# First stage of a graph-attention layer: er's product before the last y tile, kx in halves, Vs^T block sums singly, closing reductions moved

### Which function is being tuned?

```python
# B, N, T, F, K = 16, 1024, 12, 16, 3; x is (B, N, T, F); xh = layer-norm of x over N
xp = transpose(xh, (0, 1, 3, 2))
lhs_t = einsum('bnft,n->btf', xp, U1) @ U2
rhs_t = einsum('f,bnft->bnt', U3, xp)
E = softmax(einsum('tu,buv->btv', Ve, sigmoid(einsum('btn,bnu->btu', lhs_t, rhs_t) + be)), axis=1)
x_tat = einsum('bnft,btu->bnfu', xp, E)
lhs_s = einsum('bnft,t->bnf', x_tat, W1) @ W2
rhs_s = einsum('f,bnft->btn', W3, x_tat)
S = softmax(einsum('nm,bmv->bnv', Vs, sigmoid(einsum('bnt,btm->bnm', lhs_s, rhs_s) + bs)), axis=1)
rhs_c = einsum('kij,bij,bift->kbjft', cheb, S, x_tat)
x = x + relu(einsum('kbjft,kfo->bjot', rhs_c, Theta))
# then, on tokens: t = t + (dense layer + top-2 of 10 rank-4 adapters)(layer-norm(t))
```

### What does the change do?

In the first stage: er's product is issued ahead of the last y tile, not behind it. kx is made, rounded and subtracted in two halves, and the first y tile waits for each half by itself. lr's low parts move ahead of y tile 5 and between it and the Vs^T part. The block sums T1 to T4 stand singly: T1 at the start of a step, T2 or T4 behind the copy of rg, T3 at the end; the block parts come in the order B11, B21, B22, T4 and T3, T1, T2. The rows of cheb and W are taken from step 0 or 1 on, so that the last ones are done in step 15 and not in the drain, and the reduction across partitions that closes the stage is issued by GpSimd ahead of its low parts of the drain. SyncE's bs loads stand between the stores of y tiles, cheb loads end one step earlier, and the first x is loaded behind ua and ident. In the second stage the five closing operations of the layer-norm's moments move from the batch's last tile behind the next low parts on GpSimd.

```diff
@@ -128,13 +127,23 @@
             link(nc.gpsimd.tensor_tensor(sd[:, :], sd[:, :], sq1[:, :], ALU.add))
...
-            if j == NT - 1:
...
-                link(nc.gpsimd.tensor_tensor(stat[:, 1], sdd[:, :], sq1[:, :], ALU.subtract))
+        def stat_close(pool, s_stat, base, stored):
+            n = [base + stat_at[NT - 1] + 4]
...
+            wait(pool, *stored)
+            link(nc.gpsimd.tensor_tensor(stat[:, 0], ref[:, :], sd[:, :], ALU.add))
+            link(nc.gpsimd.tensor_tensor(stat[:, 1], sdd[:, :], sq1[:, :], ALU.subtract))
...
@@ -237,14 +246,18 @@
                     return (vstage[:, t, 0:HN], vstage[:, t + VT, 0:HN], vstage[:, t + VT, HN:N], vstage[:, t, HN:N],
                             vtmp[:, 0], vtmp[:, 1], vstage[:, t + VT, 0:HN])[f]
+                V_ORDER = (V_B11, V_B21, V_B22, V_T3, V_T1, V_T2)
                 def v_now(i):
                     if not isinstance(i, int) or i < V0 or i > V0 + 2 * VT:
                         return []
                     t, u = divmod(i - V0, 2)
-                    parts = [(t - 1, V_T4)] if u == 0 and t else []
-                    return parts + ([(t, 3 * u + f) for f in range(3)] if t < VT else [])
+                    parts = [(t, f) for f in V_ORDER[3 * u:3 * u + 3]] if t < VT else 3 * [None]
+                    return parts + ([(t - 1, V_T4)] if u == 0 and t else [])
+                v_at = {part: n for n, part in enumerate(p for i in range(V0, V0 + 2 * VT + 1) for p in v_now(i) if p)}
                 def batch_steps(eng, step):
...
                 with nc.Block() as block:
                     @block.sync
                     def _(sp):
-                        sp.dma_start(xf[:, 0], x_b[0]).then_inc(s_x[0], 16)
                         sp.dma_start(ua[:, :, :], a["ua"].rearrange("(t p) c -> p t c", p=P)).then_inc(s["c0"], 16)
                         sp.dma_start(ident[:, :], a["ident"]).then_inc(s["c0"], 16)
+                        sp.dma_start(xf[:, 0], x_b[0]).then_inc(s_x[0], 16)
                         for dst, src in ((lrm, "lrm"), (sel_t, "sel_t"), (sel_u3, "sel_u3"), (sel_f, "sel_f"),
...
                         def load_cheb(k, d):
-                            sp.dma_start(cring[:, k], cheb_t[d, k]).then_inc(s_ck[k], 16)
-                        for k in range(K):
-                            load_cheb(k, 1)
+                            sp.dma_start(cring[:, k], cheb_t[(d + 1) % NT, k]).then_inc(s_ck[k], 16)
+                        for k in (0, 2, 1):
+                            load_cheb(k, 0)
...
@@ -284,11 +297,6 @@
                             sp.wait_ge(s_lrpad, 1)
                             sp.dma_start(lr[0:48, :, :], lr_d[0]).then_inc(s_lr, 16)
-                        def second_pair():
-                            for i in range(2):
-                                sp.wait_ge(s_z, 2 + 2 * i)
-                                sp.dma_start(bst[:, i], a["bs"][2 + i]).then_inc(s_bs[i], 16)
                         def step(i, par, p, load, d=0):
                             if load:
                                 sp.wait_ge(s["q"], i + 1)
@@ -298,25 +306,22 @@
                                 for t in range(NT):
                                     sp.wait_ge(s["yl"], 8 * p + t + 1)
                                     sp.dma_start(y_d[p, :, t], yt[:, t % 4, :, :]).then_inc(s_yst[t % 4], 16)
-                                    if t == 6:
+                                    if i is None and t in (2, 5):
+                                        sp.wait_ge(s_z, 2 if t == 2 else 4)
+                                        sp.dma_start(bst[:, t // 3], a["bs"][2 + t // 3]).then_inc(s_bs[t // 3], 16)
+                                    if t == (6 if i is None else 7):
                                         sp.wait_ge(s["lrl"], 2 * p + 2)
                                         for g in range(2):
                                             sp.dma_start(lr_d[p, :, g], lrt[64 * g:64 * g + 48, :]).then_inc(s["lrst"], 16)
-                            if not (isinstance(d, int) and d == 0):
-                                after = 0 if isinstance(d, int) and d == NT - 1 else d + 1
-                                wait(sp, s["chmax"], 3 * d - 2 + 2 * par)
+                            if i is not None and d < NT - 1:
+                                sp.wait_ge(s["chmax"], 3 * d + 1 + 2 * par)
                                 for k in ((0,), (2, 1))[par]:
-                                    load_cheb(k, after)
-                        step(0, 0, None, True)
-                        step(1, 1, 0, True)
-                        with sp.Fori(1, B // 2 - 1) as d:
-                            step(2 * d, 0, 2 * d - 1, True, d)
-                            step(2 * d + 1, 1, 2 * d, True, d)
-                        step(B - 2, 0, B - 3, False, NT - 1)
-                        first_pair()
-                        step(B - 1, 1, B - 2, False, NT - 1)
-                        second_pair()
+                                    load_cheb(k, d + 1)
+                        for i in range(B):
+                            if i == B - 1:
+                                first_pair()
+                            step(i, i % 2, i - 1 if i else None, i < B - 2, i // 2)
                         step(None, 0, B - 1, False)
                         sp.wait_ge(s["lrst"], 32 * B)
                         for h in range(4):
...
-                            pool.wait_ge(s["wmax"], d)
-                            pool.dma_start(wstage[:, :], a["wt"].rearrange("(t p) o -> t p o", p=P)[d + 1]).then_inc(s["w"], 16)
-                        for d in range(1, B // 2 - 1):
+                            t = (d + 1) % NT
+                            wait(pool, s["wmax"], d)
+                            pool.dma_start(wstage[:, :], a["wt"][t * P:(t + 1) * P, :]).then_inc(s["w"], 16)
+                        load_w(1)
+                        for d in range(1, B // 2):
                             for par in range(2):
                                 if 2 * d + par == V0 - 1:
                                     all_reduce_vs()
                                 x_low(2 * d + par, par)
-                            load_w(d)
-                        x_low(B - 2, 0)
-                        pool.wait_ge(s["wmax"], NT - 1)
-                        pool.dma_start(wstage[:, :], a["wt"][0:P, :]).then_inc(s["w"], 16)
-                        x_low(B - 1, 1)
+                                if par == 0 and d < NT - 1:
+                                    load_w(d + 1)
+                        pool.wait_ge(s["aC"], 4)
+                        nc.gpsimd.partition_all_reduce(am_all[:, CHEB:9], amax[:, CHEB:9], P, ABSMAX).then_inc(s["allC"], 1)
                         def low(f, src):
                             pool.wait_ge(s_hi, f + 1)
@@ -392,8 +398,6 @@
                         nc.gpsimd.tensor_tensor(z[:, 0, 1], z[:, 0, 1], z[:, 0, 0], ALU.subtract).then_inc(s_comb, 1)
                         low(A_S2, z[:, 0, 0])
                         low(A_S1, zs[:, :])
-                        pool.wait_ge(s["aC"], 4)
-                        nc.gpsimd.partition_all_reduce(am_all[:, CHEB:9], amax[:, CHEB:9], P, ABSMAX).then_inc(s["allC"], 1)
...
@@ -518,23 +520,29 @@
                             wait(dve, s["kll"], p)
                             for h in range(2):
-                                nc.vector.tensor_scalar(klf[:, h, 0:48], w2r[:, :], er[:, h, 12:13], None, ALU.mult).then_inc(s["klf"], 1)
-                            nc.vector.tensor_scalar(klf[:, :, 64:112].rearrange("p h (g u) -> p h g u", g=4),
-                                                    er[:, :, 0:12].unsqueeze(2).broadcast_to([HC, 2, 4, T]),
-                                                    w3r[:, 0:1], None, ALU.mult).then_inc(s["klf"], 1)
-                            wait(dve, s["kh"], p)
-                            wait(dve, s["kl"], p)
-                            for h in range(2):
+                                nc.vector.scalar_tensor_tensor(klf[:, h, 0:48], w2r[:, :], 1.0, er[:, h, 12:13].broadcast_to([HC, 48]),
+                                                               ALU.mult, ALU.mult).then_inc(s["klf"], 1)
+                                nc.vector.scalar_tensor_tensor(klf[:, h, 64:112].rearrange("p (g u) -> p g u", g=4),
+                                                               er[:, h, 0:12].unsqueeze(1).broadcast_to([HC, 4, T]), 1.0,
+                                                               w3r[:, 0:1].unsqueeze(2).broadcast_to([HC, 4, T]),
+                                                               ALU.mult, ALU.mult).then_inc(s["klf"], 1)
+                            wait(dve, s["kh"], 2 * p)
+                            wait(dve, s["kl"], 2 * p)
+                            def base_factor(h):
                                 nc.vector.tensor_tensor(kf[:, h], er[:, h, 0:12].unsqueeze(1).unsqueeze(3).broadcast_to([HC, K, T, F]),
```

(136 more changed lines are left out.)

21 lines of the change are left out of this document (11 added, 10 removed).

### What does the profiler show before the change?

The page is one execution under the profiler, slowest core; times in us unless marked ns, Lnnn a source line. Parts: engine busy times, 40 slices in busy tenths (PEclk is TensorE's granted clock), DMA queues, the critical chain, the costliest instruction groups (busy, mean ns, idle before and its releaser), DMA issues. The chain is left out here.

```text
span 2862.7 us, 56446 instructions
## 1 busy us (share of the span) xinstructions
PE 2750.9 (96%) x21448; PEld 1894.2 (66%) x21448; DVE 2072.4 (72%) x3331; ACT 1495.5 (52%) x2081; POOL 1802.1 (63%) x1533
## 2 busy tenths in 40 slices
PE   8989879999999999999999999999999999959999
PEld 6766646676667676667676667676667666635665
DVE  5788857777777777777777777777777767768552
ACT  5677745555555555555555555555555555532221
POOL 2333335777776777767777767777767777725553
PEclk9999999999999999999999999999999999979999
DMA  5555565554545545554545455555545455453331
GB/s 201 190 193 174 183 204 170 151 170 143 185 132 184 173 139 180 152 173 140 183 131 187 134 186 160 160 167 154 176 140 179 141 171 151 128 159 94 100 94 51
DMA packets 571681, 449.44 MB, mean 157 GB/s; under 512 B 25046, under 2 KB 514646, under 8 KB 571422
## 3 DMA queue, kind: packets, MB, share of 16 engines
q1 hardware_dynamic: 569102, 437.20, 49.5%
q0 software_dynamic: 2320, 8.76, 0.9%
HBM read 376.67 MB, written 69.21 MB: 156 GB/s over the span
## 5 line engine op out<-in xcount | busy, mean ns | idle before, releaser
L1405 PE MATMUL p_l<-vt_split,sig 128*128 128x512 f16 x5376 | 1213.7, 379 | 11.5 <-PEq L260 11.5
L1405 PEld LDWEIGHTS p_l<-vt_split,sig 128*128 128x128 f16 x5376 | 517.1, 98 | 573.5 <-issue 14.0
L1103 POOL TENSOR_TENSOR sig<-z,sig 128x512 f16<-128x512 f32 x381 | 544.1, 1449 | 514.0 <-ACT sig L1300 499.7
L1427 PE MATMUL p_d<-y_split,p_split 128*128 128x192 f16 x9216 | 794.6, 246 | 8.0 <-DVE p_split L1183 8.0
L1427 PEld LDWEIGHTS p_d<-y_split,p_split 128*128 128x128 f16 x9216 | 765.9, 98 | 25.1 <-DVE p_split L1183 9.0
L1179 DVE SCALAR_TENSOR_TENSOR p_k<-cheb_tile,fac,p_c 128x1024 f32<-128x1024 f32 x384 | 479.1, 1275 | 318.4 <-PE p_c L1414 314.1
L1183 DVE TENSOR_TENSOR p_split<-p_k,p_split 128x1024 f16<-128x1024 f32 x384 | 592.8, 1544 | 3.4 <-ACT p_split L1310 3.4
L1310 ACT ACTIVATE p_split<-p_k 128x1024 f16<-128x1024 f32 x384 | 404.3, 1053 | 256.9 <-DVE p_k L1179 248.3
L1288 ACT ACTIVATE z<-z 128x1024 f32<-128x1024 f32 x126 | 132.2, 1049 | 351.3 <-DVE z L1170 351.3
L1300 ACT ACTIVATE sig<-z 128x512 f16<-128x512 f32 x381 | 218.0, 619 | 93.1 <-POOL z L1114 81.4
L1840 PE MATMUL p_o<-z_split,w_split 128*128 128x384 f16 x1536 | 258.7, 326 | 0.0
(11 more groups left out here) (231 smaller groups left out, 3212.6 us busy)
## 6 DMA issues: line engine op xcount, KB each, us to landing
cheb_tile<-in_cheb SPq DMA_DIRECT2D x384, 512.0 KB, 4.9
bs_tile<-in_bs SPq DMA_DIRECT2D x128, 512.0 KB, 3.4
y_scratch<-yt SPq DMA_DIRECT2D x128, 288.0 KB, 2.2
y_split<-y_scratch SPq DMA_DIRECT2D x128, 288.0 KB, 5.3
xf<-in_x SPq DMA_DIRECT2D x16, 768.0 KB, 6.0
cheb_rows<-in_cheb SPq DMA_DIRECT2D x24, 512.0 KB, 4.5
x_res<-in_x SPq DMA_DIRECT2D x128, 96.0 KB, 2.1
x_scratch<-hold SPq DMA_DIRECT2D x128, 96.0 KB, 1.7
```

The costliest lines, as they stand in the source:

```text
L1103: nc.gpsimd.tensor_tensor(sig[:, par, f, 1], src, sig[:, par, f, 0], ALU.subtract).then_inc(s_lo, 1)
L1405: last = nc.tensor.matmul(p_l[:, bank], sig[:, par, f, w, t * P:(t + 1) * P], vt[:, v, x, t], start=(start and t == 0 and w == 0 and x == ...
L1427: last = nc.tensor.matmul(p_d[:, j % 2, 0:C], pkx[:, w, k, t], yx[:, bp, t, m, k * C:(k + 1) * C], start=(t == 0 and k == 0 and w == 0 and ...
```

### How long did it take before?

| | |
|---|---|
| time, median of 3 runs | 2867.61 us (2866.09 to 2873.79) |
| profiled execution, time / span | 2864.53 us / 2862.7 us |
| PE busy | 2750.9 us, 96% |
| DVE busy | 2072.4 us, 72% |
| ACT busy | 1495.5 us, 52% |
| POOL busy | 1802.1 us, 63% |
| first stage, 204 to 228 us: PE / DVE / ACT / POOL busy | 21.23 / 20.77 / 17.89 / 8.18 of 24 us |
| second stage begins on PE | 414.73 us |

### What was expected?

In the first stage TensorE was taken as nearest its limit but stopping for VectorE. Terms 8.5 + 3 + 6 = 17.5 us, less 1 for the start, gave 16.5 us saved, so 2851 us; range 2839 to 2862 us, 8 times in 10.

### Did it help?

The kernel now needs 1.0% less time.

The changed kernel takes 2838.27 us (median of 4, 2833.86 to 2842.36) against 2866.85 us before: ratio 0.9896, 95% interval 0.9879 to 0.9914, so 1.0% faster. The profiled execution took 2833.86 us, the shortest of its four, and its span is 2832.0 us; the profiles therefore differ by 30.7 us and the medians by 28.6 us.

A forecast was written before the change was run, and what follows sets the result against it.

The forecast's parts named there:

- the drain: First stage, after the last batch: two maxima of 1.21 us each leave VectorE, less waiting for stores, about 3 us saved.
- The change of stage: Between first and second stage: with the reduction ahead of the low parts, some 6 us saved, perhaps 7.
- The close of the layer-norm: Second stage: the close moves on GpSimd, which does not bound that stage, so it gains nothing.
- The steps of the first stage: First stage: some 40% of TensorE's 22.3 us of waits for kl and kx comes back, 8 to 9 us.
- The start: First loads: the new order gains 0, may lose up to 3 us; 1 us was taken off the sum.
- The path to the other side: First stage, mid-step: VectorE becomes the limit, each of 15 steps lengthens about 1 us, ending near 2873 us.
- The waits for y tiles: First stage: T2 and T4 in mid-step push low parts of y, so these waits grow; no size given.

### Why was the prediction right in direction and too small?

The kernel became 28.6 us faster (2866.85 to 2838.27 us, ratio 0.9896), where 16.5 us were forecast. By the profiles, which differ by 30.7 us, three stretches shortened. The 15 steps of the first stage lost 15.6 us; the largest single part of that is kx made in halves. The second stage lost 11.2 us, since the layer-norm's close no longer stands ahead of GpSimd's low parts. The change of stage lost 5.4 us. In what follows, er is the small product from which both factors come, kl the factor of the two lr products and kx that of the eight y tiles; the drain is what is left of batch 15 behind the last step.

**The close of the layer-norm, forecast as nothing: wrong, and the largest miss.** The step that failed is that GpSimd does not bound the second stage, so that moving its five closing operations there is worth nothing. GpSimd's busy share in that stage is 71% (1515.7 of 2120 us), but what counts is the moment. At each batch boundary the five operations delayed the last low parts of the sigmoid's factors. VectorE may write the next z only when these are done; it also waited behind its own last piece of p_split, which took 2.12 us beside the late low parts and 1.33 us in the changed kernel. TensorE, busy there nearly all the time, waited up to 0.7 us for z. The row was in the trace before: 9.9 us of TensorE's waits for z in 15 places, as many as there are batch boundaries. With only the close put back, the changed kernel took 2846.12 us, ratio 0.9928 in place of 0.9896, and the waits were there again, 11.2 us in 17 places.

**The steps of the first stage, forecast as 8 to 9 us: mis-sized; they gave 15.6 us in the profile.** The forecast priced them as 40% of TensorE's waits for kl and kx and had no other term. Those waits fell by less, from 19.8 to 14.7 us within the steps, and the one for kx grew (10.7 before, 13.0 after). What the forecast lacked is TensorE's busy time in the same steps, which fell from 325.1 to 315.2 us. By the times, er's product alone put back cost about 1 us, the sums alone about 4 us, and kx alone made in one piece 10.6 us (2849.14 us). The first two lie within what the intervals allow by chance; by the profiles the steps were 4.3, 4.1 and 14.1 us longer.

The halves alone, added to the kernel before, gave nothing that can be told in the time (ratio 0.9996, 0.9986 to 1.0006). By the lengths of the steps they are worth about the same in both kernels: 0.50 to 0.55 us in ten of 15 steps of the kernel before, 0.59 to 0.61 us in nine of 15 of the changed one, about 9 us over 15 steps. What differs is the clock, below, and the waits. Everything but the halves moves the standing from kl to kx (with kx in one piece 22.0 us for kx and 2.3 for kl, before 10.7 and 9.1); the halves alone shorten the one for kx (3.6 us) and leave the one for kl (9.5 us). That the parts need each other is therefore not shown. The new order of lr's low parts, the factors kf made one at a time around kl's low part, and the new form of klf were never tried by themselves; what they give or cost is open.

**A part of this is TensorE's clock, which no term of the sum held.** In the steps of the profile before, the granted clock fell to half, and 5.2 us of clock were missing between 240 and 280 us (four windows of 10 us at 0.70, 0.95, 0.90 and 0.93). The windows of the kernel before around the fall (us, busy us of PE, PEld, DVE, ACT, POOL; then the granted clock, the DMA share and GB/s):

```profile
240.00:242.00 2.00, 1.12 (x13) 1.02 (x11) 1.97 (x7) 1.28 (x3) 0.00 (x0) 1.00 0.69 250
242.00:244.00 2.00, 1.59 (x8) 0.76 (x9) 2.00 (x6) 1.38 (x3) 0.00 (x0) 1.00 0.00 0
244.00:246.00 2.00, 2.00 (x6) 0.49 (x4) 2.00 (x2) 1.97 (x3) 0.00 (x0) 0.52 0.87 292
246.00:248.00 2.00, 1.92 (x9) 1.19 (x9) 1.78 (x9) 0.35 (x2) 0.00 (x0) 0.50 0.98 278
```

TensorE had just waited 1.28 us for kl. 48 us earlier it had waited as long, and the lr products behind the wait kept their speed. The two places in the timeline of TensorE before:

```profile
194.48 2.76 PE L826 MATMUL p_t<-xt,kl 96*128 96x512 f16 x12 [1.29 <-DVE kl L532]
...
242.41 3.71 PE L826 MATMUL p_t<-xt,kl 96*128 96x512 f16 x12 [1.28 <-DVE kl L532]
```

With kx in one piece TensorE waited 1.78 us for kx in six steps. In four of them the clock fell, and the first three y tiles took 6.24 us three times and 7.91 us once, in the other two 4.88 us: 7.1 us more in all. In the changed kernel no wait in the steps was over 1.19 us. In its profile, and in those with er, the sums, the close or the reduction put back, the clock was 1.00 in every window of 10 us from 30 to 360 us. 1.00 is 2.4 GHz and 0.50 is 1.2 GHz. The Trainium skill, page "TensorE: Matmul & The Clock Gate", Part 1, has a gate that passes half of the pulses when the engine was not busy; the rows agree, 0.50 behind the pauses. How much of the 15.6 us the clock gave back is not settled: 5.2 us of missing clock are the bound from the profile, and the two steps with it in the kernel before were together only about 2 us longer than their neighbours (25.35 and 24.49 us against about 24.0 us). How often an execution loses its clock was not tried.

**er ahead of the last y tile gave little, since it meets GpSimd.** The copy of er comes one y tile, 1.6 us, earlier, but klf, which is made from it, then runs during GpSimd's product on x and takes up to 1.9 us; over the stage klf's first parts cost VectorE 27.0 us, and 13.7 us with er's product put back. That is about 0.9 us a step, over half of what the earlier copy gains.

**The drain, forecast as 3 us faster: wrong.** It took 22.9 us, not less than the 21.7 us of before; with the close put back, and the first stage as changed, it took 21.8 us. Two maxima left VectorE, but TensorE now waited 1.6 us for z (0.6 us with the close put back) and VectorE 1.1 us for lr's stores. The drain did not shorten in either profile; why is read from these waits and was not tried.

**The change of stage, forecast as 6 us: right.** 11.7 us became 6.3 us, and with the reduction alone put back the stretch was 11.6 us again. In the times this part is not resolved (ratio 0.9906, 0.9890 to 0.9923, against 0.9896). The start was 0.6 us later, forecast as 1.

**The path to the other side, VectorE as the limit in mid-step, did not occur.** The block sums took 0.67 to 0.68 us each in the changed kernel; before, half of them took 1.44 to 2.02 us. The waits for y tiles did not grow (6.4 before, 5.4 us after), though the forecast had them growing.

### What carries over to other kernels?

Read the waits of the critical engine in the stage that a side edit touches, also where the engine edited is far from busy: a wait that recurs once per batch (9.9 us in 15 places) is the price of what stands in the wrong order there. Test a part both by taking it out of the changed kernel and by adding it alone to the old one, and then compare the steps one by one, with the granted clock beside them: here the same part measured 10.6 us one way and nothing the other way, while its usual worth was 0.6 and 0.5 us a step; the steps that broke the pattern most were those in which the clock fell.

### What did the runs show of the hardware?

- GpSimd paused on both sides of the reduction across partitions. Moved ahead of the low parts it was recorded 6.20 us after the engine was free, and the next elementwise operation 7.36 us after the reduction. In the kernel before the pause ahead was 5.99 us, and the one behind fell into the closing of the stage. Around an earlier reduction of the changed kernel, at 129.54 us, the pauses were 7.38 and 7.24 us. The Trainium skill, page "GPSIMD Engine Reference", section "Instruction dispatch", gives approximately 6 µs for the first call to a freshly loaded kernel of this engine; the pauses of 5.99 and 6.20 us agree with it, those of 7.24 to 7.38 us are longer, and no run here shows that loading is the cause of any.
- The same VectorE operation had two costs: 0.67 and 1.45 us for a block sum of 128 x 512, and 0.19 and 1.90 us for a klf part of 96 x 48. Each block sum of over 1.4 us in the kernel before, and each klf part of 0.4 us or more in the changed kernel, overlaps a GpSimd operation. The price can fall on the other side too: at 299.79 us of the changed kernel a block sum kept its 0.68 us, and the GpSimd product around it took 3.42 us in place of about 2.1 us. The Trainium skill, page "SBUF — State Buffer", section "SBUF: two separate sides", says that an operation of VectorE with two inputs in SBUF and one of GpSimd that reads SBUF lock each other out of a shared port pair; the rows agree.
- A pause of 1.28 us of TensorE behind its transposes and moment products was followed by about 7 us at half clock in one step of the kernel before, at 244 to 251 us, and by none in another. A step with such a fall took 25.35 us, its neighbour 24.00 us. So a short wait can cost more than its length.
